# Heads attention of one Perceiver layer: tokens in four parts of 256 in place of two of 512, token rows loaded into four buffers

**Profile.** The page is one execution under the profiler, slowest core; times in us unless marked ns, Lnnn a source line. Parts: engine busy times, 40 slices in busy tenths (PEclk is TensorE's granted clock), DMA queues, the critical chain, the costliest instruction groups (busy, mean ns, idle before and its releaser), DMA issues.

```text
span 3732.3 us, 58106 instructions
## 1 busy us (share of the span) xinstructions
PE 3397.2 (91%) x18620; PEld 2932.3 (79%) x18620; DVE 2159.4 (58%) x3492; ACT 1626.5 (44%) x2976; POOL 689.1 (18%) x840
## 2 busy tenths in 40 slices
PE   7899797989878699979589999999999999999987
PEld 6788666778756578875378888888889999999876
DVE  3366532536532444422467766777777777777777
ACT  3223222323221113331166665555556666666665
POOL 0144200033300111101123331121111112221211
PEclk9989598989769799959799999999999999999998
DMA  2433032253223322124277767777777788888887
GB/s 99 147 107 108 16 113 99 93 164 102 64 71 100 109 91 75 56 75 147 73 226 230 225 213 223 236 242 241 240 243 250 253 252 260 269 264 273 281 290 253
DMA packets 227075, 641.22 MB, mean 172 GB/s; under 512 B 26192, under 2 KB 77808, under 8 KB 226960
## 3 DMA queue, kind: packets, MB, share of 16 engines
q1 hardware_dynamic: 190592, 524.75, 41.3%
q0 software_dynamic: 34256, 110.81, 12.3%
q10 hardware_dynamic: 2112, 4.19, 0.3%
HBM read 568.30 MB, written 71.45 MB: 171 GB/s over the span
## 4 chain that ended last, share of the span: by engine, by line
PE 43%; DMA 3%; issue 2%; DVE 1%; ACT 1%; POOL 0%; SPq 0%; DVEq 0%; POOLq 0%; ACTq 0%
PE bank L1817 16%; PE bank L1819 9%; PE bank L1832 5%; PE bank L1834 4%; PE bank L1833 4%; DMA raw<-in_e_w 2%; PE bank L1804 2%; PE bank L1837 1%; PE bank L1836 1%; DVE e_gu_lo L1696 0%; ACT e_gu_hi L1754 0%; DMA out<-e_y,e_sidx 0%; DVE e_dn_lo L1696 0%; POOL tmp_slots L1681 0%; ACT e_dn_hi L1754 0%
## 5 line engine op out<-in xcount | busy, mean ns | idle before, releaser
L1817 PE MATMUL bank<-e_xT,e_gu_hi 128*128 128x512 f32 (+8 forms) x3696 | 766.9, 349 | 20.0 <-DVE e_xT L1703 9.1
L1817 PEld LDWEIGHTS bank<-e_xT,e_gu_hi 128*128 128x128 f32 x3696 | 612.1, 189 | 69.0 <-issue 15.1
L1696 DVE TENSOR_TENSOR e_gu_lo<-raw,e_gu_hi 128x1024 fp32r<-128x1024 f32 x468 | 563.9, 1224 | 116.3 <-ACT e_gu_hi L1754 111.9
L1754 ACT ACTIVATE e_gu_hi<-raw 128x1024 fp32r<-128x1024 f32 x468 | 485.2, 1053 | 118.4 <-DMA raw<-in_e_w 81.5
L1819 PEld LDWEIGHTS bank<-e_xT,e_gu_lo 128*128 128x128 f32 x3696 | 480.6, 191 | 14.5
L1819 PE MATMUL bank<-e_xT,e_gu_lo 128*128 128x256 f32 (+8 forms) x3696 | 485.8, 274 | 0.0
L1696 DVE TENSOR_TENSOR e_dn_lo<-raw,e_dn_hi 128x1024 fp32r<-128x1024 f32 x252 | 308.7, 1225 | 92.7 <-ACT e_dn_hi L1754 86.9
L1832 PE MATMUL bank<-e_dn_hi,e_hT 128*128 128x512 f32 x780 | 317.2, 407 | 4.6 <-POOL e_wcol L1661 4.6
L1834 PE MATMUL bank<-e_dn_hi,e_hT 128*128 128x512 f32 x780 | 308.7, 396 | 0.0
L1833 PE MATMUL bank<-e_dn_lo,e_hT 128*128 128x512 f32 x780 | 308.4, 395 | 0.0
L1754 ACT ACTIVATE e_dn_hi<-raw 128x1024 fp32r<-128x1024 f32 x252 | 265.2, 1052 | 31.5 <-DMA raw<-in_e_w 31.5
(11 more groups left out here) (304 smaller groups left out, 5986.8 us busy)
## 6 DMA issues: line engine op xcount, KB each, us to landing
raw<-in_e_w SPq DMA_DIRECT2D x720, 512.0 KB, 4.8
c_cT<-in_ctxT SPq DMA_DIRECT2D x32, 1024.0 KB, 6.0
h_raw<-in_heads_w SPq DMA_DIRECT2D x48, 512.0 KB, 3.8
q_hw<-in_head_w SPq DMA_DIRECT2D x32, 512.0 KB, 3.2
m_raw<-in_wo SPq DMA_DIRECT2D x64, 256.0 KB, 2.7
tmp_kvr<-c_row SPq DMA_DIRECT2D x32, 384.0 KB, 4.3
q_x<-in_x SPq DMA_DIRECT2D x8, 512.0 KB, 3.3
m_wv<-in_head_v SPq DMA_DIRECT2D x32, 128.0 KB, 2.0
```

The costliest lines, as they stand in the source:

```text
L1696: v.tensor_tensor(w_at(j)[1][:], raw_at(j)[:], w_at(j)[0][:], ALU.subtract).then_inc(s.w_lo, 1)
L1754: act.activation(w_at(j)[0][:], raw_at(j)[:], ACT.Copy).then_inc(s.w_hi, 1)
L1817: pe.matmul(out[:, :, 0:n], w[0][:, k, :], xT[:, k, :, 0:n], start=(k == 0), stop=False)
```

**Starting point.**

| | us |
|---|---|
| median of 3 runs | 3734.66 |
| the profiled execution | 3733.94 |
| its span | 3732.3 |
| TensorE busy | 3397.2 (91%) |
| VectorE busy | 2159.4 (58%) |
| ScalarE busy | 1626.5 (44%) |
| GpSimd busy | 689.1 (18%) |
| granted TensorE clock, mean | 0.924 |
| heads stage: first load issued at | 1204.66 |
| first projection begins at | 1252.48 |
| TensorE busy from 1300 to 1350, 216 matmuls, clock 1.00 | 50.00 |
| eight batches among the second 24 pieces | 1398.26 to 1575.34 |
| TensorE busy from 1600 to 1700, clock 0.59 | 79.76 |
| GpSimd's cast of a weight piece, each | 1.043 |
| VectorE's split of a weight piece, each | 1.223 |
| VectorE's take of a projection, 64 x 512, each | 0.756 |
| a weight piece from issue to landing, median | 3.8 |

**Reference program.**

```python
x = x + _L0_xattn_ref(_layernorm(x), ctx_2048, ...)
x = x + _L0_attn_ref(_layernorm(x), Wq, bq, Wk, bk, Wv, bv, Wo, bo)
x = x + _L0_ffn_ref(_layernorm(x), ...)

def _L0_attn_ref(x, Wq, bq, Wk, bk, Wv, bv, Wo, bo):
    B, S, H, D = 16, 64, 16, 64
    q = (x @ Wq.T + bq).reshape(B, S, H, D)   # k and v alike
    q = _apply_rope(q, cos, sin)              # the same angles for q and k of one token
    k = _apply_rope(k, cos, sin)
    qk = jnp.einsum('bshd,bstd->bsht', q, k) / sqrt(D)   # within a token: head against head
    att = softmax(qk)
    out = jnp.einsum('bsht,bstd->bshd', att, v)
    out = jnp.swapaxes(out, 1, 2).reshape(B, S, E)
    return out @ Wo.T + bo
```

**Modification.** The stage works in four parts of 256 tokens (four batches, two tiles). Each part projects all 24 pieces, so pieces are loaded, split and projected four times with half the columns; parts lie on alternating partition halves. The batches of a part are worked between the projections of the next part, one for every six pieces, and only those of the last part alone. `xT` holds 256 columns. Token rows have four buffers with a semaphore each, and the first two tiles and three weight pieces are issued before the rest; the later tiles' norms go between steps of the attention.

```diff
+PARTS = 4
+QB = B // PARTS
+QT = T // PARTS
+XTILES = QT // P
...
-        x = sb("x", [P, D])
+        x = [sb(f"x{i}", [P, D]) for i in range(HTILES)]
         xn = [sb(f"xn{i}", [P, D]) for i in range(HTILES)]
-        xT = pair("xT", [P, KC, HT])
+        xT = pair("xT", [P, KC, QT])
...
-        hT = [sb(f"T{n}", [P, HALF_B * GRP, NH, LQ // GRP]) for n in "qkv"]
+        hT = [sb(f"T{n}", [P, QB * GRP, NH, LQ // GRP]) for n in "qkv"]
...
-            turns()
-            for i in range(HALF_B):
-                steps(i, PIECE + 3 * i)
+            for part in range(1, PARTS):
+                turns(part)
+                for i in range(QB):
+                    steps((part - 1) * QB + i, part * PIECE + PER * i)
             alone()
...
-                    if t > 0:
-                        sp.wait_ge(s.x_free, t)
+                    if t >= HTILES:
+                        sp.wait_ge(s.x_free, t - HTILES + 1)
                     for b in range(2):
-                        sp.dma_start(x[b * LQ:(b + 1) * LQ, :], rows[2 * t + b]).then_inc(s.x_in, 16)
+                        sp.dma_start(x[t % HTILES][b * LQ:(b + 1) * LQ, :], rows[2 * t + b]).then_inc(x_in[t % HTILES], 16)
...
-                load_x(0)
-                load_w(0)
+                for t in range(XTILES):
+                    load_x(t)
+                for j in range(HRING):
+                    load_w(j)
                 sp.dma_start(bias[:], d.heads_b[:, :]).then_inc(s.c_in, 16)
                 sp.dma_start(bmask[:], d.bmask[:, :]).then_inc(s.c_in, 16)
-                for t in range(1, HTILES):
+                for t in range(XTILES, HTILES):
                     load_x(t)
-                    load_w(t) if t < HRING else None
                 for j in range(HRING, PIECE):
                     load_w(j)
-                    if j % 4 == 0 and j // 4 <= HTILES:
-                        load_x(HTILES - 1 + j // 4)
-                for i in range(HALF_B):
-                    for j in range(3):
-                        load_w(PIECE + 3 * i + j)
-                    if i > 0:
-                        store(i - 1)
-                for i in range(HALF_B - 1, B):
+                for part in range(1, PARTS):
+                    for i in range(QB):
+                        at = part * PIECE + PER * i
+                        for j in range(PER):
+                            load_w(at + j)
+                        if i < XTILES and (part + 1) * XTILES + i < TT and (part + 1) * XTILES + i >= HTILES:
+                            load_x((part + 1) * XTILES + i)
+                        if (part - 1) * QB + i > 0:
+                            store((part - 1) * QB + i - 1)
+                for i in range((PARTS - 1) * QB - 1, B):
...
-                for j in range(2 * PIECE):
+                for j in range(PARTS * PIECE):
...
                 def first():
                     norm(0)
                     split_weights(0)
-                    for t in range(HTILES):
-                        if t + 1 < HTILES:
-                            norm(t + 1)
+                    for t in range(XTILES):
+                        norm(t + 1)
                         split_x(t)
                     split_weights(1)
...
-                    if j % 4 == 2 and j // 4 < HTILES:
-                        norm(HTILES + j // 4)
+                    if j == 4:
+                        norm(HTILES - 1)
                     take_odd(j)
 
-                def turns():
-                    for t in range(HTILES, 2 * HTILES):
+                def turns(part):
+                    for t in range(part * XTILES, (part + 1) * XTILES):
                         split_x(t)
-                    mask(0)
+                    mask((part - 1) * QB)
 
                 def step(i, j):
-                    ahead(j)
-                    take_odd(j)
-                    invert(i)
-                    if i + 1 < HALF_B:
-                        mask(i + 1)
-                    ahead(j + 1)
-                    take_odd(j + 1)
-                    ahead(j + 2)
-                    take_odd(j + 2)
+                    for k in range(PER):
+                        ahead(j + k)
+                        take_odd(j + k)
+                        if k == 1:
+                            invert(i)
+                        if k == 2 and (i + 1) % QB:
+                            mask(i + 1)
+                    t = (i // QB + 2) * XTILES + i % QB
+                    if i % QB < XTILES and HTILES <= t < TT:
+                        norm(t)
                     take_out(i)
...
                 def exps(i):
@@ -1044,31 +1056,37 @@
 
                 def first():
                     root(0)
-                    for t in range(HTILES):
-                        if t + 1 < HTILES:
-                            root(t + 1)
+                    for t in range(XTILES):
+                        root(t + 1)
                         take_x(t)
 
                 def piece(j):
-                    if j % 4 == 2 and j // 4 < HTILES:
-                        root(HTILES + j // 4)
+                    if j == 4:
+                        root(HTILES - 1)
                     take_even(j)
 
-                def turns():
-                    for t in range(HTILES, 2 * HTILES):
+                def turns(part):
+                    for t in range(part * XTILES, (part + 1) * XTILES):
                         take_x(t)
 
                 def step(i, j):
                     exps(i)
                     take_even(j)
+                    take_even(j + 1)
                     take_v(i)
-                    take_even(j + 1)
+                    take_even(j + 2)
+                    take_even(j + 3)
                     take_pT(i)
-                    take_even(j + 2)
+                    take_even(j + 4)
+                    take_even(j + 5)
+                    t = (i // QB + 2) * XTILES + i % QB
+                    if i % QB < XTILES and HTILES <= t < TT:
+                        root(t)
...
-                    if t % HTILES > 1:
-                        pe.wait_ge(s.xT_lo, 2 * t - 2)
...
-                            mm = pe.matmul(ps[PROJ[j % 2]][:], parts[a][:, k, :], xT[z][:, k, :],
+                            mm = pe.matmul(ps[PROJ[j % 2]][:, 0:QT], parts[a][:, k, :], xT[z][:, k, :],
...
                         turn_x(t)
 
-                def turns():
-                    for t in range(HTILES, 2 * HTILES):
+                def turns(part):
+                    for t in range(part * XTILES, (part + 1) * XTILES):
                         turn_x(t)
-                    pe.wait_ge(s.xT_lo, 4 * HTILES)
-                    scores(0)
+                    pe.wait_ge(s.xT_lo, 2 * XTILES * (part + 1))
+                    scores((part - 1) * QB)
 
                 def step(i, j):
                     project(j)
+                    project(j + 1)
                     turn_v(i)
-                    if i + 1 < HALF_B:
+                    if (i + 1) % QB:
                         scores(i + 1)
-                    project(j + 1)
+                    project(j + 2)
+                    project(j + 3)
                     turn_p(i)
-                    project(j + 2)
+                    project(j + 4)
+                    project(j + 5)
                     weighted(i)
```

More of the change, by code:

```diff
@@ L817, in heads @@
         sb = lambda n, s, t=F32: ctx.enter_context(nc.sbuf_tensor(f"h_{n}", s, t))
-        s = semaphores(nc, ctx, "h", "raw_in0 raw_in1 raw_in2 c_in x_in x_free xn_ready xn_free ln sq spare x_turned xT_hi xT_lo"
+        s = semaphores(nc, ctx, "h", "raw_in0 raw_in1 raw_in2 c_in x_in0 x_in1 x_in2 x_in3 x_free xn_ready xn_free ln sq spare x_turned xT_hi xT_lo"
                        " w_hi w_lo proj_done taken_act taken_dve score_done masked mx shift exps inverse turned pT_taken v_turned"
@@ L822, in heads @@
         raw_in = (s.raw_in0, s.raw_in1, s.raw_in2)
+        x_in = (s.x_in0, s.x_in1, s.x_in2, s.x_in3)
         raw = [sb(f"raw{i}", [P, KC * P]) for i in range(HRING)]
@@ L842, in heads, with rows_of @@
         PIECE = 3 * KC
+        PER = PIECE // QB
         PROJ, XT, SC, PT, VG, OG = (0, 1), ((2, 3), (4, 5)), (2, 3), (4, 5), 6, 7
-        def rows_of(half):
-            return slice(half * DH, (half + 1) * DH)
+        def rows_of(part):
+            return slice(part % 2 * DH, (part % 2 + 1) * DH)
         def phases(first, pieces, turns, steps, alone):
@@ L912, in norm @@
                 def norm(t):
-                    norm_tile(v, x, stats, mv, sd, rstd, xn[t % HTILES], s, t, 2)
+                    v.wait_ge(x_in[t % HTILES], (t // HTILES + 1) * 32)
+                    layernorm_steps(v, x[t % HTILES], stats, mv, sd, rstd, xn[t % HTILES], s, t)
                 def split_x(t):
@@ L917, in split_x @@
                         v.wait_ge(s.xT_hi, 2 * t + m + 1)
-                        at_t = slice(t % HTILES * P, (t % HTILES + 1) * P)
+                        at_t = slice(t % XTILES * P, (t % XTILES + 1) * P)
```

(82 more changed lines are left out.)

**Outcome.** New time over old: 0.9922, so faster.

The changed kernel takes 3706.95 us (median of 4 runs, 3703.65 to 3708.33) against 3735.16 us for the kernel before: 28 us less, ratio 0.9922, interval 0.9905 to 0.9939. The forecast was 3718 us, in a range of 3704 to 3736.

A forecast was written before the change was run, and what follows sets the result against it. TensorE was taken to bound the heads stage's middle, loads its start and one batch's chain its end. Start -20, projections +18, turns +8 and batches -23 sum to -17 us, so 3718 us, range 3704 to 3736.

The forecast's parts named there:

- The start: Start of the heads stage: two tiles suffice, loads no longer queue behind the norm, projections begin near 1232; 20 us less.
- The batches: End of the heads stage: twelve batches rather than eight worked among projections, 4 x 5.7 us; 23 us less.
- What bounds a batch alone: End of the heads stage: the chain of one batch bounds it; a batch alone takes 10.84 us, among projections 5.1.
- The projections: Middle of the heads stage: 96 pieces at 0.124 us a matmul take 286 us against 268; 18 us more.
- The turns: Between parts of the heads stage: three turns of two tiles, about 4 us each, some slower clock behind; 8 us more.
- The weights' ring of three buffers: Load, cast, split in the heads stage: can't hold 2.97 us a piece; 32 us more, 3750 us; slower had chance 0.12.
- ScalarE's extra table loads: Heads stage: the extra sqrt between exponentials costs ScalarE table loads, off the path; no time was added for it.

**Why the prediction was right in sign and in its two large gains, and which term was off.**

The main cause of the measured 28 us: the two ends of the heads stage shrank, the start by 20.4 us and the batches worked alone by 44.9 us, while the middle grew by 38.8 us (27.9 in the projections with their batches, which TensorE bounds, 10.9 in the turns, the stretches in which the next tokens are turned and split before their first projection). A batch moved out of the end is cheaper because TensorE ran there at half the clock: 10.84 us against 4.9 to 5.1 us beside projections.

- **The start, forecast 20 us less, measured 20.4.** It was said that loads would no longer stand behind the norm of a single row buffer, that two tiles suffice, and that the third tile's norm would still delay the second split. All three are in the trace: the first projection comes 27.4 us after the first load in place of 47.8. With the buffers and the order alone, halves kept, it comes after 32.2 us and the kernel takes 3721.41 us, against 3736.33 for the kernel before beside it. With the four parts but one buffer and the old order it comes after 34.3 us and the kernel takes 3713.21 us, against 3705.92 for the changed kernel beside it, whose own first projection came after 25.5 us in that trace: two traces of one kernel differ by 1.9 us here.
- **The batches, forecast 23 us less, measured 23.5.** The stretch of batches alone fell by 44.9 us. Four more batches among the projections cost 17.4 us there and two more first scores 4.0 us in the turns. With four parts but eight batches alone again, the kernel took 3731.37 us against 3705.92, more than with halves and loads ahead (3721.41): without this the four parts would cost more than they bring.
- **What bounds a batch alone, forecast as its chain: that was wrong, though its price of 10.84 us was read rightly.** In four such batches before TensorE was busy for 40.42 of 43.36 us, at a granted clock of 0.50. With 16 more matmuls put into each batch that the kernel before works alone, the clock was 1.00, a batch took 7.25 us and the kernel 3715.92 us in place of 3732.60. Less the 1.9 us of the added work, 5.3 us are left, close to the 4.9 to 5.1 us that a batch costs among projections. Work moved out of the end is cheaper because it runs at 2.4 GHz beside the projections, and only to a small part because waits are hidden: TensorE's idle time was 2.94 us in four batches, 0.7 us each. Whether those short waits or the kind of matmuls kept the clock at the lower level is open, as the added work changed both. The forecast's term held all the same, because it was read from rows in which the lower clock was already at work, and not because the cause was known. The Trainium skill, "TensorE: Matmul & The Clock Gate", Part 1 ("What's actually happening"), lists two states of the clock, 1.2 GHz for an idle engine and 2.4 GHz for a busy one. The stretches at 0.50 and 1.00 agree with the two levels. With an idle engine as the condition of the lower one this stretch doesn't agree: the profile has the engine busy for 93% of it at 0.50.
- **The projections, forecast 18 us more, measured 7.7: this is the term that was mis-sized.** The prediction took 0.124 us for a matmul of 256 columns, from one of 224 columns (0.110) and wider ones; it is 0.120. Times 2304 matmuls that is 9 us of the 10. TensorE's timeline of the kernel before holds the very width, in the experts stage, which the prediction did not read:

```profile
1883.13 1.11 PE L1819 MATMUL bank<-e_xT,e_gu_lo 128*128 128x256 f32 x8
1884.07 2.02 PE L1817 MATMUL bank<-e_xT,e_gu_hi 128*128 128x512 f32 x8
```

  Eight take 0.94 us there, 0.1175 each, which would have given +2 to 3 us: nearer, though 5 us short. The groups of 256 columns alternate there with wider ones. The Trainium skill, "TensorE: Matmul & The Clock Gate", Part 2 ("Back-to-back issue gap"), gives columns / 2.4 GHz + 2.5 ns for a matmul by itself; an estimate by it is 0.109 us for 256 and 0.216 for 512 columns, +3 us for the whole. The trace shows both longer, 0.120 and 0.233, and their ratio, which carries the term, is 0.515 in place of 0.506: that small difference is most of the 5 us between +3 and the measured 7.7.
- **The turns, forecast 8 us more with their slower clock, measured 7.6 to 9.8.** Each turn ends with the scores of the next batch, its first scores. Without them the three turns took 11.4 us in place of 6.7 (+4.8); +2.8 us are mostly slow first groups of the pieces, and some 2.2 us first scores at the lower clock. The prediction left out that three turns hold three first scores and not one; the 4 us of the two more are counted with the batches above.
- **The weights' ring of three buffers, the way to a slower time, didn't bind.** It was feared that loads would land too late for a piece every 3 us. Twice the pieces moved, at 123 to 175 GB/s in place of 68 to 112, and a piece still landed in 4.0 us (median; 3.8 before). TensorE had no wait for weights in the pieces.
- **ScalarE's extra table loads stayed off the path,** as forecast. Norms between exponentials add eight, of 1.28 us each, and TensorE was busy all through the stretches in which they lie.

The sum by the trace is -20.4 + 7.7 + 9.8 - 23.5 = -26.4 us for the stage, against a forecast of -17; the projections make up 10 us of the difference, which put the 3706.95 us only 3 us above the lower edge of the range (3704 to 3736).

One thing stays open. Loads ahead alone took 15 us off the kernel before, and added matmuls beside its eight batches alone took 17 us. No run has both without the four parts, so it is not shown that the four parts are the best way to the 28 us.

**What to carry to other kernels.**

Where a stage's middle is bound by TensorE and its ends are not, halving the tile moves work from the ends into the middle. Price the middle by the distance between starts of the very matmul shape, which another stage of the same trace may hold: the distance is multiplied by thousands, so 4 ns made 9 us here, and even the row of the right width left 5 us. Before calling a tail of small matmuls a chain of waits, read TensorE's busy time and granted clock there: the same instructions at half the clock look like a slow chain, and beside dense work a batch took about half the time. Two remedies for the same wait (more buffers, fewer tiles) don't add up: 15.6 and 13.5 us gave 20.4.

**What was not expected of the hardware.**

Adding 1.9 us of matmuls to a batch made it 3.6 us shorter (7.25 against 10.84 us), because the granted clock went from 0.50 to 1.00. Without them it had stayed at 0.50 through four batches in a row with TensorE busy 93% of the time in the profile. With 256 columns in place of 512 the weight loads are busy for the whole stretch of pieces (71.66 of 72.33 us, before 110.17 of 137.14), and a matmul still costs little over half: 0.120 against 0.233 us. Whether the loads or the matmuls set the 0.120 was not separated. In the experts stage, from 1880 to 1960, the loads were busy for 67.9 of 80 us, and 256 columns took 0.1175.
